# A dot-interaction tower rebuilt: eight looked-up tables written straight into xT, the gram let out by quadrant, a 32x32 block transpose in place of packing DMAs

## What was changed

The program is rewritten around the same plan of 16 tiles and eight units, without loops.

- Eight tables are hot (2, 3, 8, 9, 22 to 25), 18 are gathered: 288 gathers, not 304; 64 one-hots, not 56. All eight are staged at once. There are three one-hot buffers, not two. A bank of two looked-up tables is copied straight into the two `xT` of its unit, without `held`.
- Features stand in `xT` in another order (dense, gathered, hot); the first layer's weights are laid out on the host to match.
- The gram is 128 x 108 a group of four samples. Of a chunk of eight groups each quadrant of 32 partitions is let out by one copy of 32 x 216 into `zg`: per tile 16 copies in place of 64. ScalarE takes two quadrants of even tiles and three of odd ones, VectorE the rest.
- One VectorE 32x32 block transpose of 128 x 864 a tile and one copy of 128 x 364 make `zc`, with samples on the partitions; three TensorE transposes a tile bring it back into a `t_ps` bank, from which `z_high` and `z_low` are cut. The packing DMAs are gone. Because a gram is symmetric, 14 of every 28 columns are kept, 364 rows in all; 13 of them repeat or square a feature and have zero weights.
- The layers run one unit behind, no longer two, and always in one bank; `y` leaves in four DMAs.

```diff
-    def copy_pairs(engine, copy, u, parity, slot, m, members, done):
...
-            for s in members:
-                for j in range(GROUP):
-                    nq = -(-(COLS - j) // GROUP)
-                    last = copy(zz[ROWS * j:ROWS * j + FEATS, s, :, :, 0:nq],
-                                g[ROWS * s:ROWS * s + FEATS, :, :, s, j:j + GROUP * (nq - 1) + 1:GROUP])
-            last.then_inc(done, 1)
...
-                for run in PACK:
-                    pack_run(sp, run, parity, z_pack).then_inc(z_packed, 16)
...
-                    act.copy(held[:, :, hs[0]:hs[-1] + 1, :].rearrange("d a h s -> d h a s"),
-                             bank[:, 0:2 * len(hs), :].rearrange("d (h a) s -> d h a s", a=2)).then_inc(copied, 1)
...
+HOT = (2, 3, 8, 9, 22, 23, 24, 25)
...
+    def fills(u):
+        out = [("hot", u, 0), ("hot", u, 1), ("cold", 2 * u, 0), ("hot", u, 2), ("cold", 2 * u, 1)]
+        if u:
+            out.append(("z", 2 * u - 1, 0))
+        out += [("cold", 2 * u, 2), ("hot", u, 3), ("cold", 2 * u, 3), ("cold", 2 * u, 4)]
+        out += [("cold", 2 * u + 1, r) for r in range(3)] + [("z", 2 * u, 0)]
+        return out + [("cold", 2 * u + 1, 3), ("cold", 2 * u + 1, 4)]
...
+        def gram_out(t, j, c):
+            own = g_ps[c % 2][ROWS * j:ROWS * (j + 1), :, FEATS * j:FEATS * (j + 1)]
+            to = zg[t % 2][ROWS * j:ROWS * (j + 1), :, GROUPS * c:GROUPS * (c + 1)]
+            return to, own.rearrange("r n g -> r g n")
+        ACT_PARTS = [(0, 1), (0, 1, 2)]
+        DVE_PARTS = [(2, 3), (3,)]
...
+            def look_up(u, h):
+                c = h // 2
+                bank = begin(("hot", u, c)) if h % 2 == 0 else t_ps[NUMBER["hot", u, c] % 2]
+                if u == 0:
+                    pe.wait_ge(table_cut, h + 1)
+                pe.wait_ge(onehot_ready, NH * u + h + 1)
+                if h % 2 == 1 and c + 1 < HOT_PAIRS:
+                    spread_indices(u, c + 1)
+                out = bank[:, 2 * (h % 2):2 * (h % 2) + 2, :].rearrange("d a s -> d (a s)")
+                for part in (hot_low, hot_high):
+                    for k in range(HOT_ROWS):
+                        last = pe.matmul(out, part[:, h, P * k:P * (k + 1)], onehot[(NH * u + h) % ONEHOTS][:, k, :],
+                                         start=(part is hot_low and k == 0),
+                                         stop=(part is hot_high and k == HOT_ROWS - 1))
+                last.then_inc(looked_up, 1)
+                if h % 2 == 1:
+                    pe.wait_ge(looked_up, NH * u + h + 1)
+                    pe.sem_inc(filled, 1)
...
+            def gram(t, c):
+                n = CHUNKS * t + c
+                if c == 0:
+                    pe.wait_ge(emptied, NUMBER["cold", t, RUNS - 1] + 1)
+                    if t == 0:
+                        pe.wait_ge(pads_zero, 1)
+                if n >= 2:
+                    pe.wait_ge(out_act, n - 1)
+                    pe.wait_ge(out_dve, n - 1)
+                for i in range(GROUPS):
+                    s0 = GROUP * (GROUPS * c + i)
+                    four = xT[t % 2][:, s0:s0 + GROUP, :]
+                    last = pe.matmul(g_ps[c % 2][:, i, 0:WIDE], four.rearrange("d s f -> d (s f)"),
+                                     four[:, :, 0:FEATS], start=True, stop=True)
+                last.then_inc(gram_done, 1)
...
+            def turn_z(t):
+                bank = begin(("z", t, 0))
+                pe.wait_ge(z_packed, t + 1)
+                for q in range(PQ):
+                    last = pe.transpose(bank[:, q, :], zc[:, P * q:P * (q + 1)], ident[:])
+                last.then_inc(filled, 1)
...
+            for u in range(UNITS):
+                even, odd = 2 * u, 2 * u + 1
+                for h in range(4):
+                    if u:
+                        gram(even - 1, h)
+                    look_up(u, h)
+                turn(even, 0)
+                look_up(u, 4)
+                look_up(u, 5)
+                turn(even, 1)
+                if u:
+                    turn_z(even - 1)
+                turn(even, 2)
+                look_up(u, 6)
+                look_up(u, 7)
+                turn(even, 3)
+                turn(even, 4)
+                if u + 1 < UNITS:
+                    spread_indices(u + 1, 0)
+                for i in range(CHUNKS):
+                    gram(even, i)
+                    if u:
+                        layer(u - 1, i)
+                    if i == 1:
+                        turn(odd, 0)
+                turn(odd, 1)
+                if u:
+                    layer(u - 1, 4)
+                turn(odd, 2)
+                if u:
+                    layer(u - 1, 5)
+                turn_z(even)
+                if u:
+                    layer(u - 1, 6)
+                turn(odd, 3)
+                turn(odd, 4)
+            for i in range(CHUNKS):
+                gram(TILES - 1, i)
+            turn_z(TILES - 1)
+            for i in range(LAYERS):
+                layer(UNITS - 1, i)
+
+        @block.vector
+        def _(dve):
+            def one_hot(u, h):
...
+            def pack(t):
+                dve.wait_ge(out_act, CHUNKS * (t + 1))
+                dve.wait_ge(out_dve, CHUNKS * (t + 1))
+                dve.transpose(zf[:].rearrange("p (f g) -> p g f", g=FEATS), zg[t % 2][:]).then_inc(z_turned, 1)
+                dve.wait_ge(z_turned, t + 1)
+                if t:
+                    dve.wait_ge(filled, NUMBER["z", t - 1, 0] + 1)
+                dve.tensor_copy(zc[:, 0:PAIR_ROWS].rearrange("p (g k) -> p g k", k=PER_STEP),
+                                zf[:, 0:STEP * (FEATS - 1)].rearrange("p (g c) -> p g c", c=STEP)[:, :, 1:PER_STEP + 1]
+                                ).then_inc(z_packed, 1)
+            def cut_z(t):
+                half = slice(P * (t % 2), P * (t % 2 + 1))
+                bank = t_ps[NUMBER["z", t, 0] % 2]
+                own = xT[t % 2][:, :, 0].rearrange("d (n j) -> d j n", j=GROUP)
+                dve.wait_ge(emptied, NUMBER["z", t, 0] + 1)
+                dve.tensor_tensor(z_low[:, 0:PQ, half], bank[:, 0:PQ, :], z_high[:, 0:PQ, half].bitcast(F32),
+                                  ALU.subtract)
+                dve.tensor_tensor(z_low[:, PQ, half].rearrange("d (j n) -> d j n", j=GROUP), own,
+                                  z_high[:, PQ, half].bitcast(F32).rearrange("d (j n) -> d j n", j=GROUP),
+                                  ALU.subtract).then_inc(z_cut, 1)
+            def cut_h(u, i):
...
+            for u in range(UNITS):
+                even, odd = 2 * u, 2 * u + 1
+                if u:
+                    copy_gram(even - 1, 0)
+                    copy_gram(even - 1, 1)
+                one_hot(u, 3)
+                if u:
+                    copy_gram(even - 1, 2)
+                else:
+                    cut_table(4)
+                    cut_table(5)
+                one_hot(u, 4)
+                if u:
+                    copy_gram(even - 1, 3)
+                    pack(even - 1)
+                else:
+                    cut_table(6)
+                    cut_table(7)
+                one_hot(u, 5)
+                one_hot(u, 6)
+                if u:
+                    cut_z(even - 1)
+                one_hot(u, 7)
+                copy_gram(even, 0)
+                copy_gram(even, 1)
+                if u:
+                    cut_h(u - 1, 0)
+                copy_gram(even, 2)
+                if u:
+                    cut_h(u - 1, 1)
+                copy_gram(even, 3)
+                if u:
+                    cut_h(u - 1, 2)
+                    cut_h(u - 1, 3)
+                pack(even)
+                if u + 1 < UNITS:
+                    one_hot(u + 1, 0)
+                cut_z(even)
+                if u + 1 < UNITS:
+                    one_hot(u + 1, 1)
+                if u == 0:
...
+            def copy_hot(u, c):
+                bank = begin(("hot", u, c))
+                if c == 0 and u:
+                    act.wait_ge(gram_done, CHUNKS * 2 * u)
+                place = NC + 1 + 2 * c
+                for a in range(2):
+                    last = act.copy(xT[a][:, :, place:place + 2],
+                                    bank[:].rearrange("d (h a) s -> d a s h", a=2)[:, a])
+                last.then_inc(emptied, 1)
...
+            def copy_z(t):
+                bank = begin(("z", t, 0))
+                half = slice(P * (t % 2), P * (t % 2 + 1))
+                if t >= 2 and t % 2 == 0:
+                    act.wait_ge(h_done, (LAYERS - 1) * (t // 2 - 1) + M1)
+                act.copy(z_high[:, 0:PQ, half], bank[:, 0:PQ, :])
+                act.copy(z_high[:, PQ, half].rearrange("d (j n) -> d j n", j=GROUP),
+                         xT[t % 2][:, :, 0].rearrange("d (n j) -> d j n", j=GROUP)).then_inc(emptied, 1)
```

More of the change, by code:

```diff
@@ L13, with pair_rows, dlrm_tower @@
 P = 128
+HOT = (2, 3, 8, 9, 22, 23, 24, 25)
 HOT_TABLE = 1000
 HOT_ROWS = 8
-MAX_HOT = 7
```

(206 more changed lines are left out.)

641 lines of the change are left out of this document (168 added, 473 removed).

## The program it belongs to

```python
e = jnp.stack([tbl_f[ids[:, f]] for f in range(26)], axis=1)      # 2048 x 26 x 128
combined = jnp.concatenate([dense[:, None, :], e], axis=1)         # 2048 x 27 x 128
interactions = jnp.einsum('bfd,bgd->bfg', combined, combined)
iu0, iu1 = np.triu_indices(27, k=1)
z = jnp.concatenate([dense, interactions[:, iu0, iu1]], axis=1)    # 128 + 351
h = jnp.concatenate([z, dense], axis=1)                            # 607
h = jnp.maximum(h @ W_top1 + b_top1, 0.0)                          # 512
h = jnp.maximum(h @ W_top2 + b_top2, 0.0)                          # 256
y = h @ W_top3                                                     # 1
```

## Baseline

| what | value |
|---|---|
| time, median of 3 | 464.83 us (462.33 to 466.82) |
| the profiled execution, its time / its span | 462.69 us / 460.9 us |
| mean granted TensorE clock, share of full speed | 0.913 |
| PE (matmul) busy | 375.0 us, 81% |
| PEld (weight load) busy | 360.7 us, 78% |
| DVE (VectorE) busy | 292.2 us, 63% |
| ACT (ScalarE) busy | 310.5 us, 67% |
| POOL (GpSimd) busy | 301.2 us, 65% |
| instructions | 8767 |
| DMA | 20422 packets, 29.78 MB, 65 GB/s |

### Profiler output for the unedited kernel

The page is one execution under the profiler, slowest core; times in us unless marked ns, Lnnn a source line. Parts: engine busy times, 40 slices in busy tenths (PEclk is TensorE's granted clock), DMA queues, the critical chain, the costliest instruction groups (busy, mean ns, idle before and its releaser), DMA issues.

```text
span 460.9 us, 8767 instructions
## 1 busy us (share of the span) xinstructions
PE 375.0 (81%) x2952; PEld 360.7 (78%) x2952; DVE 292.2 (63%) x652; ACT 310.5 (67%) x816; POOL 301.2 (65%) x322
## 2 busy tenths in 40 slices
PE   4353779788878996899968995999878997795995
PEld 3353779688868996899968995999878997794984
DVE  6274677688937884479637874579637865434721
ACT  2324527898786768677676778677776769868833
POOL 5787777777777777777777777777777777000130
PEclk9655989999989999799979998899979997988999
DMA  5447212212221222122211222222211221000010
GB/s 135 153 161 210 65 53 60 57 55 74 65 63 53 68 68 64 57 57 73 69 51 51 74 66 59 55 58 72 67 51 51 73 64 55 20 18 2 4 33 1
DMA packets 20422, 29.78 MB, mean 65 GB/s; under 512 B 8602, under 2 KB 14006, under 8 KB 20394
## 3 DMA queue, kind: packets, MB, share of 16 engines
q0 software_dynamic: 10080, 20.08, 16.4%
q1 hardware_dynamic: 8054, 7.60, 5.2%
q10 hardware_dynamic: 2260, 1.77, 1.3%
HBM read 26.54 MB, written 0.01 MB: 58 GB/s over the span
## 4 chain that ended last, share of the span: by engine, by line
ACT 27%; SPq 23%; PE 23%; DMA 10%; issue 8%; DVE 7%; ACTq 1%
SPq L294 23%; ACT z L618 12%; DMA stage<-in_tbl 7%; ACT xT L889 7%; PE g_ps L470 7%; PE t_ps L429 5%; DVE z L618 4%; PE h_ps L478 3%; ACT xT L853 3%; DVE onehot L648 2%; PE h_ps L480 2%; PE h_ps L479 2%; DMA z_pack<-z 2%; ACT h L867 2%; PE t_ps L443 2%
## 5 line engine op out<-in xcount | busy, mean ns | idle before, releaser
L394 POOL DMA_INDIRECT emb<-in_tbl,idx x304 | 294.7, 970 | 95.8 <-issue 91.1
L618 DVE COPY z<-g_ps 27x56 f32<-27x56 f32 (+1 forms) x512 | 125.2, 245 | 44.2 <-PE g_ps L470 37.6
L470 PE MATMUL g_ps<-xT 128*123 128x104 f32 x1024 | 133.4, 279 | 12.5 <-ACT xT L889 5.1
L648 DVE TENSOR_TENSOR onehot<-s_ps,row_of 125x2048 fp32r<-125x2048 f32 x56 | 127.0, 2288 | 21.7 <-PE s_ps L412 20.5
L618 ACT COPY z<-g_ps 27x56 f32<-27x56 f32 (+1 forms) x512 | 126.5, 247 | 16.6 <-PE g_ps L470 10.0
L470 PEld LDWEIGHTS g_ps<-xT 128*123 128x123 f32 x1024 | 126.5, 198 | 14.1 <-ACT xT L889 5.6
L429 PE MATMUL t_ps<-onehot,hot 125*128 125x256 f32 x896 | 125.2, 296 | 11.8 <-DVE onehot L648 10.2
L429 PEld LDWEIGHTS t_ps<-onehot,hot 125*128 125x128 f32 x896 | 115.9, 199 | 13.5 <-issue 10.8
L889 ACT COPY xT<-t_ps 128x512 f32<-128x512 f32 x80 | 82.7, 1069 | 1.4 <-PE t_ps L443 1.0
L443 PE MATMUL t_ps<-ident,emb 128*128 128x128 f32 x320 | 52.6, 292 | 23.6 <-ACT xT L889 15.5
L443 PEld LDWEIGHTS t_ps<-ident,emb 128*128 128x128 f32 x320 | 39.5, 151 | 26.7 <-ACT xT L889 17.8
(11 more groups left out here) (71 smaller groups left out, 285.1 us busy)
## 6 DMA issues: line engine op xcount, KB each, us to landing
emb<-in_tbl,idx POOLq DMA_INDIRECT x304, 2.5
stage<-in_tbl SPq DMA_DIRECT2D x7, 500.0 KB
emb<-in_r_dense_features SPq DMA_DIRECT2D x16, 64.0 KB
w2s<-in_W_top ACTq DMA_DIRECT2D x1, 512.0 KB, 4.0
wz<-in_W_top ACTq DMA_DIRECT2D x1, 512.0 KB
wd<-in_W_top ACTq DMA_DIRECT2D x1, 256.0 KB
wz<-in_W_top ACTq DMA_DIRECT2D x1, 256.0 KB
z_pack<-z SPq DMA_DIRECT2D x14, 8.0 KB
```

The lines of the kernel that those rows point to most:

```text
L394: pool.indirect_dma_start(emb[:, slot, slot_of[f + 1], :], None, tables[f][:, :], bass.IndirectOffsetOnAxis(ap=idx[:, 2 * u + slot, f:f + ...
L470: last = pe.matmul(g_ps[i // 2 % 2][0:P - ROWS + FEATS, i % 2, n * WIDE:(n + 1) * WIDE], x[:, s0:s0 + GROUP, :].rearrange("d s f -> d (s f ...
L618: last = copy(zz[ROWS * j:ROWS * j + FEATS, s, :, :, 0:nq], g[ROWS * s:ROWS * s + FEATS, :, :, s, j:j + GROUP * (nq - 1) + 1:GROUP])
L648: dve.tensor_tensor(onehot[h % 2][:], here, rows, ALU.is_equal).then_inc(onehot_ready, 1)
```

## Expected

TensorE's work with its stalls was taken to bound the kernel: 48.5 us of work plus 4.5 of stalls, 53 us a unit. First unit 63, seven units 371 and tail 34 gave 468 us, range 444 to 485.

## Timing with the edit

Run time went up by 15.8%.

The changed kernel is slower: 535.47 us (median of 10, 534.3 to 543.65) against 463.57 us (median of 10, 459.56 to 466.82), a ratio of 1.158, 95% interval 1.1535 to 1.1625. One of the ten executions after (543.65 us), like the one of 501.18 us further down, fell in a slower state that a program shows now and then; the ratios leave such executions out. The profiled execution has a span of 533.9 us, 73.0 us above the 460.9 us of before.

What follows compares the result with a forecast made beforehand.

Steps and rivals of the forecast that it cites:

- TensorE with its stalls sets the pace, and ScalarE and VectorE have room: In the middle units: TensorE busy 43.4 of 50 us plus stalls bounds the unit; ScalarE and VectorE have slack.
- said to run close behind at 45 us a unit: In the middle units: GpSimd's gathers run close behind TensorE, falling to 36 gathers, 45 us a unit.
- 44.9 us a unit plus 3.6 for the new pieces: TensorE's own work in a middle unit: 44.9 us before the change, 48.5 us after it.
- The terms for a table, the transposes, the wider gram and the ids: TensorE's added work a unit: eighth table 2.1 us, transposes 0.7, wider gram 0.6, spreading ids 0.2.
- The eighth table's lookups, put at 2.1 us a unit: In each unit: 16 more TensorE matmuls for an eighth hot table, 2.1 us.
- I estimate 4.5 us: TensorE stalls in a middle unit: down from 6.7 to 4.5 us, some going with ScalarE's shorter queue, new ones coming.
- 63 us: First unit: TensorE's 32 us of work by 60 us, about what the unit asks, plus one more table landing.
- 34 us: Tail: gram 8, letting out, transpose and cutting 7, layers 15, store 4, all estimates; 34 us.
- The layers were put at 15 us: In the tail: the last layers take 15 us of the 34.
- nearly no stalls and 443 us: Rival for the middle units: copies no longer hold TensorE, unit 49.5 us, kernel 443 us; no separate chance given.

Runs made afterwards that it cites:

- the four repairs: Kernel after with the sixth one-hot before packing, weights cast later, last unit's layers in two banks, first-unit tables cut one at a time: 492.75 us.

## Looking back

### Why the prediction was wrong

The forecast was 468 us, 444 to 485, with slower by over 1% the likeliest (0.53). The direction was right; the time was 535.47 us, 15.8% above before, and far outside the range.

**The main cause.** TensorE sets the pace of this kernel, and the rewrite traded time of engines that had room for time of TensorE: it must wait for what its neighbours do in a worse order, and it has more to do. Both show in its sums over the span. Before it was busy for 375.0 us and stood for 85.9; after it was busy for 416.5 and stood for 117.4. With four orders of work put right and no instruction added or taken away, the kernel took 492.75 us, 42.7 us less than the change: more than half of the 72 us lost. In that profile (490.8 us) TensorE stands for 86.8 us, as long as before the change, and is busy for 404.0: the 12.5 us by which the same matmuls got shorter go with fewer stretches at half clock (the mean granted clock is 0.91 in the kernel after and 0.956 in this one). The 29.9 us that the span is still above that of before are nearly all work, 29.0 us.

The largest part of the order hangs on one line. VectorE turned and packed the gram (2.3 us) before it made the one-hot that the sixth lookup of a unit needs; in each unit looked at TensorE stood for 2.75 us, then worked at half clock for some 3 us. With that one-hot made first, the kernel took 510.5 us, 25.0 us less. On the side of the work, the eighth table cut to an eighth of itself on top of the four repairs gave another 14.1 us (478.63 us).

**That TensorE with its stalls sets the pace, and ScalarE and VectorE have room: right as far as busy time goes.** ScalarE's busy time fell by 129 us and VectorE's by 29, and the kernel got slower. GpSimd, said to run close behind at 45 us a unit, came to wait 55.2 us in 200 for TensorE. But an engine with room can still be waited for, if its work comes in the wrong order, as VectorE's did.

**TensorE's work, 44.9 us a unit plus 3.6 for the new pieces: the sum of 48.5 was met by luck.** One unit of the trace has 49.75 us, and with the one-hot moved 48.31 at a granted clock of 1.00. But the 44.9 us contained slow work. A unit (counted from the start of one odd tile's gram to that of the next) of the kernel before, and the part of it at half clock:

```profile
226.31:277.36 51.05, 44.88 (x370) 44.00 (x369) 34.24 (x77) 37.23 (x99) 38.74 (x41) 0.93 0.22 61
234.08:240.91 6.83, 4.59 (x22) 4.59 (x22) 1.07 (x3) 4.62 (x12) 5.00 (x7) 0.50 0.17 48
```

Of the 44.88 us, 4.59 were worked at 0.50. In the layers at the end a matmul comes every 0.21 us at 0.50 and every 0.12 us at 1.00, so at full clock the 4.59 us would be some 2.6 and the whole about 43 us (an estimate from these rows). The new work is then over 5 us a unit at full clock and not 3.6. The terms for a table, the transposes, the wider gram and the ids were too small together, and the half clock in the basis made up for it. The eighth table's lookups, put at 2.1 us a unit, are on the path: with 15 of their 16 matmuls left out the kernel took 523.51 us, 12.0 less, 1.5 us a unit.

**"I estimate 4.5 us" of stalls a unit, down from 6.7: the step that failed most.** They are 8.2 us. TensorE's waits in one unit (us in total, times, longest), before, in 226.31 to 277.36 us, and after, in 260.6 to 318.57 us:

```profile
PE h_ps L478 <- ACT h L867: 3.0, 2, 2.3
PE t_ps L443 <- ACT xT L889: 2.3, 1, 2.3
PE h_ps L478 <- ACT h L870: 0.9, 1, 0.9
```

```profile
PE s_ps L292 <- DVE onehot L443: 2.7, 1, 2.7
PE g_ps L339 <- ACT xT L596: 1.5, 3, 0.6
PE t_ps L307 <- DVE z_low L482: 1.1, 1, 1.1
PE h_ps L351 <- DVE h_low L488: 1.0, 1, 1.0
PE g_ps L339 <- DVE zg L458: 1.0, 1, 1.0
```

The 6.2 us for which TensorE waited for ScalarE did shrink, to 1.7, as the prediction said; in their place came 5.8 us of waits for VectorE, which it looked for only at the z bank (1.1 us). What it didn't do was to follow VectorE's fixed order past the packing to the one-hot behind it. That order is in the diff, and the 2.29 us of a one-hot stand in the profile of before. The half clock after the stand had no term either (1.4 us a unit). A unit became 58.3 us, not 53: 37 us over the seven units, of the 66 us between the forecast of 468 and the span of 533.9.

**The first unit, up to the first gram of an odd tile, "63 us": it took 84.3 us, 21 us more.** The prediction took the 60 us by which TensorE had done 32 us of work as the length of a first unit with 31 us of work, and added the landing of one more table. The first unit in fact had 38.9 us of TensorE work, in part at half clock (the granted clock is 0.79 on the mean), and in the kernel before too the odd tile's first gram had begun only at 83.5 us. Not counted was order again: VectorE cut tables in pairs, so that a one-hot whose own table lay ready waited for the landing of a later one (TensorE stood 6.8 and 8.3 us), and ScalarE cast the weights before the copies that the odd tile's gram needs (6.2 us). The casts moved back alone brought that gram from 84.3 to 78.6 us; with both repaired it came at 73.9 us. The tables also land late: the eighth was cast at 46.9 us. The share of that alone was not tried.

**The tail, from the last tile's gram on, "34 us": it took 41.6 us.** The layers were put at 15 us, with no word of the clock. They ran from 505.8 us to near the end, some 26 us, at a granted clock of 0.50, half speed, which is 1.2 GHz. TensorE had stood for 3.5 us before z's transposes, and after that paused about 1 us after each chunk for its one PSUM bank. With two banks the clock was back at 1.00 after 6.8 us, and the tail fell to 31.0 us. Three profiles of kernels with other changes, with one bank and the same pauses, had it back after 20.5 us, with tails of 39.2 to 40.8 us: the pauses go with a longer half clock, but that it lasts to the end was seen once. The kernel before had its last layers in several banks already; the rewrite dropped that.

The Trainium skill, page "TensorE: Matmul & The Clock Gate", section "HAM oscillation — how this bites in real kernels", tells of a kernel whose waits, there for DMAs, between bursts of matmuls put the clock back, so that every following burst starts slow, at a cost beside the wait itself. The traces here agree for a wait for VectorE, though not every time: after the stand of 2.75 us the clock is 0.60 over 283.0 to 286.6 us, and the lookup in it takes 3.3 us from its first matmul to its last, where it takes 2.1 us at full clock with the one-hot made first. In one unit of the kernel with 15 of the eighth table's 16 matmuls left out the clock stayed at 1.00 after a stand of 2.77 us.

**What was held most strongly against the forecast, nearly no stalls and 443 us:** the opposite came. Even with the four repairs a unit is 55.1 us on the mean, and 54.4 at full clock: 48.3 us of TensorE work and 6.1 us of standing, in waits of 1.2 us and less; it would have had to be 49.5.

**What stays open.** Between 478.63 us and the 464.25 us of the kernel before in the same comparison lie 14.4 us. In the profile of the former TensorE is busy for 390.6 us, 15.6 more than before, and stands for 83.1, 2.8 less, so what is left is work and not waiting. z's transposes are one part (2.1 us in two units, so some 8 us by the trace, less what two fewer feature transposes a unit save), the wider gram is another. None of them was taken apart by a run. Nor was it tried what would put the clock at 1.00 in every unit.

### What to carry to other kernels

Before engines with room are relieved, look which engine sets the pace, and what it waits for. Here ScalarE was relieved of 129 us; the waits for it went, but as long ones for VectorE took their place, and 42.7 us hung on the order of unchanged instructions. When engines work through fixed orders, write down for each new piece (here the 2.3 us of turning and packing) what stands right behind it in its queue and who waits for that; put what TensorE waits for first. A stand of TensorE costs more than its length when the granted clock falls after it, and a last stage with a pause after each burst can be worked at half clock for most of its length. A busy time taken from a trace as the basis of a sum holds the clock of its stretch: look at the clock beside it.

### What the runs showed of the hardware

- A stand of TensorE of about 2.75 us was often, not always, followed by half clock: for some 3 us in the middle units of the kernel after, for over 6 us in one unit of the kernel with the weights cast later (0.52 over 6.3 us), and not at all in one unit of the kernel with 15 of the eighth table's 16 matmuls left out, where the lookup after a stand of 2.77 us took the usual 1.1 us for its second half. So a gain ahead of such a place can be lost behind it: of 5.7 us won at 84 us, 2.2 us were left at the end.
- TensorE busy for 12.10 of 16.00 us, with a pause of about 1 us after each 12 matmuls, was at a granted clock of 0.50 throughout. Once begun, the half clock of the tail lasted to the end of the kernel after (31.7 us), 20.5 us in three other profiles with the same pauses, and 6.8 us in three without them (two PSUM banks).
- ScalarE's copy of a cold bank into `xT` (128 x 512, float32, from PSUM) took 587 ns in the kernel after, which writes four features of a sample side by side and reads them 128 places apart, and 1069 ns in the kernel before, which reads in order and writes one feature of every sample in turn, 32 places apart. The number of elements is the same.
- VectorE's 32x32 block transpose of 128 x 864 float32 with a rearranged output took 1.94 us, a plain copy of 128 x 364 from its result 0.35 us.
